# Embedding rows of three batches: indirect reads in place of one-hot products

**Trace summary.** One profiled execution on the slowest core, in us unless ns is written; L12 is line 12 of the kernel. 1 busy time (PEld: TensorE's weight loads), 2 busy tenths in 40 slices (PEclk: granted clock), 3 DMA queues, 4 the chain that ended last, 5 costly groups with the idle time before them and its releaser, 6 DMA issues.

```text
span 296.2 us, 5879 instructions
## 1 busy us (share of the span) xinstructions
PE 270.6 (91%) x1645; PEld 229.9 (78%) x1646; DVE 212.1 (72%) x603; ACT 169.2 (57%) x352; POOL 162.7 (55%) x204
## 2 busy tenths in 40 slices
PE   6768999989989999998999999999899899999991
PEld 2457987768656777777998989899789799999980
DVE  8899999967995767622556899876988945545540
ACT  2554889997769659488615846314344444543530
POOL 8328999999999522268351542417047433334233
PEclk9999999999999999999999999999999999999997
DMA  4283000000000003011335260223035532322110
GB/s 117 44 241 121 2 1 1 2 0 0 0 2 1 0 3 102 6 64 45 108 97 170 39 232 28 80 71 134 2 94 163 149 78 72 78 63 53 48 53 0
DMA packets 18299, 19.02 MB, mean 64 GB/s; under 512 B 5658, under 2 KB 15383, under 8 KB 18210
## 3 DMA queue, kind: packets, MB, share of 16 engines
q1 hardware_dynamic: 16338, 13.96, 17.7%
q0 software_dynamic: 1936, 4.76, 4.4%
HBM read 13.75 MB, written 6.04 MB: 67 GB/s over the span
## 4 chain that ended last, share of the span: by engine, by line
PE 47%; DVE 11%; ACT 4%; issue 2%; POOL 1%; ACTq 0%; DVEq 0%
PE ps L1614 40%; PE ps L1981 3%; DVE hidT L1560 1%; PE ps L1760 1%; DVE e L1465 1%; DVE xB L1371 1%; ACT xB L913 1%; PE ps L1869 1%; DVE e1r L1460 1%; DVE base L1423 1%; PE ps L1870 1%; ACT hidT L1097 1%; PE ps L1671 1%; ACT e1r L999 0%; PE ps L1672 0%
## 5 line engine op out<-in xcount | busy, mean ns | idle before, releaser
L1210 DVE SCALAR_TENSOR_TENSOR acc<-ps,convw,acc 128x511 f32<-128x511 f32 (+2 forms) x60 | 44.3, 746 | 4.2 <-ACT acc L854 2.6
L1614 PE MATMUL ps<-e1r,rT 128*128 (+1 forms) x190 | 37.5, 343 | 1.8 <-DVE rT L1454 1.8
L1614 PE MATMUL ps<-e,hidT 128*128 x228 | 37.0, 311 | 0.1
L1614 PEld LDWEIGHTS ps<-e1r,rT 128*128 128x128 f32 (+1 forms) x190 | 30.4, 189 | 6.7 <-issue 2.2
L707 POOL DMA_INDIRECT sorted_rows<-xB,posi x16 | 18.4, 1150 | 30.8 <-DVE posi L1405 26.8
L1614 PEld LDWEIGHTS ps<-e,hidT 128*128 128x128 f32 x228 | 32.9, 190 | 1.1 <-issue 0.9
L1614 PE MATMUL ps<-m,xch 128*128 128x196 f32 x192 | 33.2, 330 | 0.0
L1614 PEld LDWEIGHTS ps<-m,xch 128*128 128x128 f32 x192 | 31.7, 190 | 0.1
L782 POOL DMA_INDIRECT out_h<-acc,ids x19 | 19.0, 998 | 22.6 <-DVE acc L1574 21.9
L1614 PE MATMUL ps<-rT,m1r 128*128 128x512 f32 x120 | 29.9, 402 | 0.0
L1026 ACT CAST rT<-ps 128x128 fp32r<-128x128 f32 x19 | 5.0, 265 | 42.8 <-PE ps L1870 42.8
(11 more groups left out here) (267 smaller groups left out, 644.4 us busy)
## 6 DMA issues: line engine op xcount, KB each, us to landing
BCz<-in_L_ffn_W SPq DMA_DIRECT2D x4, 576.0 KB, 6.1
acc<-sorted_rows SPq DMA_DIRECT2D x19, 98.0 KB, 2.1
acc<-sorted_rows SPq DMA_DIRECT2D x19, 96.0 KB, 2.0
stg<-in_L_ffn_W SPq DMA_DIRECT2D x4, 384.0 KB, 3.3
stg<-in_L_ffn_W SPq DMA_DIRECT2D x8, 192.0 KB, 4.0
sorted_rows<-sorted_rows SPq DMA_DIRECT2D x4, 194.0 KB, 3.3
m<-in_L_attn_mlp_W SPq DMA_DIRECT2D x1, 576.0 KB, 5.2
stg<-in_L_attn_mlp_W SPq DMA_DIRECT2D x1, 384.0 KB, 4.4
```

Source lines behind the costliest of these rows:

```text
L1210: ins = V.scalar_tensor_tensor(acc[:, n % 4, d:S], ps[:, n % 3, 0:S - d], convw[:, n % NCT, k:k + 1], acc[:, n % 4, d:S], ALU.mult, ALU.add)
L1614: return T.matmul(o, l, r, start=start, stop=stop)
```

**Old kernel.**

| | us |
|---|---|
| median of 3 runs | 298.48 (297.8 to 299.39) |
| the profiled execution | 297.99 |
| its span | 296.2 |
| PE busy | 270.6 (91%) |
| DVE busy | 212.1 (72%) |
| ACT busy | 169.2 (57%) |
| POOL busy | 162.7 (55%) |

**Task.**

```python
rows = jnp.clip(rows, 0, MAX_ROWS - 1)      # MAX_ROWS 100
cols = jnp.clip(cols, 0, MAX_COLS - 1)      # MAX_COLS 200
h = jnp.concatenate([row_emb_W[rows], col_emb_W[cols]], axis=-1)
h = h + attn_ref(layernorm(h), ...)   # rmsnorm, in_proj, conv, scan, out_proj, then rmsnorm, W1, gelu, W2
h = h + ffn_ref(layernorm(h), ...)    # gate, argmax, one expert of 4
```

**Patch.** Only the first batch is still looked up with one-hot products. PE now also multiplies slices of the positions with a unit vector, which gives each token's two table indices on its own partition (32 columns in PSUM); DVE copies them to `idx` as integers. For batches 1 to 3 POOL issues two indirect reads for each tile (128 rows of 96 floats each, 24 reads in all) that write into `h0`. All eight of batch 1 and six of batch 2 stand in POOL's order as the diff shows. DVE writes the normalised rows of all batches; those of batches 1 to 3 follow the convolutions of steps 0, 3 and 5, and the statistics of batches 2 and 3 those of steps 1 and 3. POOL takes the powers of each batch in two instructions.

```diff
+            def gather(b, t):
+                m = b * TB + t
+                for k, (table, w) in enumerate(((a["L0_tok_row_emb_W"], slice(0, DH)),
+                                                (a["L0_tok_col_emb_W"], slice(DH, D)))):
+                    g.indirect_dma_start(out=h0[:, m, w], out_offset=None, in_=table,
+                                         in_offset=bass.IndirectOffsetOnAxis(idx[:, k, t, b:b + 1], 0)
+                                         ).then_inc(h0_loaded[b], 16)
...
-            for b in range(NB):
-                ...
-                g.tensor_tensor(rstd2[:, b], var2[:, b], mhalf[:, 0:2 * TB].rearrange("p (a t) -> p a t", a=2),
-                                ALU.pow).then_inc(s["rstd_ready"], 1)
-                normalise(b)
+            pool.wait_ge(s["idx_ready"], 1)
+            for t in range(TB):
+                gather(1, t)
+            pow_first(0)
+            for t in range(TB - 1):
+                gather(2, t)
+            pow_first(1)
+            gather(2, TB - 1)
+            for t in range(TB):
+                gather(3, t)
+            pow_first(2)
+            pow_first(3)
...
# VectorE
+            dve.wait_ge(s["idx_psum"], 1)
+            V.tensor_copy(idx[:].rearrange("p k t b -> p (k t b)"), ps[:, 6, 0:2 * TB * NB]).then_inc(s["idx_ready"], 1)
...
             one_hot(0)
-            one_hot(1)
             first_stats(0)
-            one_hot(2)
-            first_norm()
+            first_norm(0)
...
             u_lo(0)
             first_stats(1)
-            one_hot(3)
-            first_stats(2)
             for step in range(NB * NCT):
                 conv(step)
-                if step == 0:
-                    first_stats(3)
+                if step in NORM_STEPS:            # {0: 1, 3: 2, 5: 3}
+                    first_norm(NORM_STEPS[step])
+                if step in STATS_STEPS:           # {1: 2, 3: 3}
+                    first_stats(STATS_STEPS[step])
...
# TensorE
             bc_index(0)
-            bc_index(1)
-            warm(3).then_inc(s["warm_done"], 1)
+            for k in range(2):
+                for t in range(TB):
+                    w = (k * TB + t) * NB
+                    last = mm(ps[:, 6, w:w + NB], rc[:, k, t * P:(t + 1) * P], pick[:, :, 0])
+            last.then_inc(s["idx_psum"], 1)
+            warm(4)
             pe.wait_ge(s["tabs_ready"], 1)
             look_up(0)
-            bc_index(2)
-            look_up(1)
-            bc_index(3)
...
             turn_u(0)
-            look_up(2)
...
             project_xbc(0)
             project_xbc(1)
-            look_up(NB - 1)
-            pe.wait_ge(s["h0_copied"], 2 * NB)
+            pe.wait_ge(s["h0_copied"], 2)
             project_z(0)
```

More of the change, by code:

```diff
@@ L173, in build @@
             bcb = early("bcb", [P, 2, S], BF16)
+            idx = early("idx", [P, 2, TB, NB], I32)
             onehot = early("onehot", [P, 2, 3, S], BF16)
@@ L285, in build @@
             e1_last_split b1_hi b1_lo b1_split ddiag_ready dummy_ready tokpos_ready tabs_ready idx_bc_ready bcb_ready
-            onehot_ready warm_ready warm_done h0_ready h0_copied var_ready rstd_half rstd_ready nmr_ready first_u_ready u_ready uT_psum
+            onehot_ready warm_ready idx_psum idx_ready h0_second h0_third h0_fourth h0_ready h0_copied var_ready rstd_half rstd_ready nmr_ready u_ready uT_psum
             uT_copied uT_split xbc_psum tap_ready conv_done silu_done z_psum z_copied xtok_psum xtok_copied
@@ L295, in build @@
         s = {n: sem(n) for n in names}
+        h0_loaded = (None, s["h0_second"], s["h0_third"], s["h0_fourth"])
         slot_loaded = (s["loaded_even"], s["loaded_odd"])
@@ L325, in build @@
         XTOK_STEPS = {5: 0, 6: 1, 7: 2, 8: 3, 10: 4, 11: 5, 12: 6, 13: 7, 16: 8, 17: 9, 18: 10, 19: 11}
+        NORM_STEPS = {0: 1, 3: 2, 5: 3}
+        STATS_STEPS = {1: 2, 3: 3}
         SCAN0 = 14
@@ L547, in _, with pow_first @@
             pool.wait_ge(s["m1_zero"], 1)
[L549 to L558, removed]
-            for b in range(NB):
-                pool.wait_ge(s["var_ready"], b + 1)
[L562 to L565, removed]
-                g.tensor_tensor(rstd2[:, b], var2[:, b], mhalf[:, 0:2 * TB].rearrange("p (a t) -> p a t", a=2),
-                                ALU.pow).then_inc(s["rstd_ready"], 1)
-                normalise(b)
+            def gather(b, t):
[5 more added lines that the diff above has]
+                                         ).then_inc(h0_loaded[b], 16)
+            def pow_first(b):
+                pool.wait_ge(s["var_ready"], b + 1)
+                g.tensor_tensor(rstd2[:, b, 1], var2[:, b, 1], mhalf[:, 0:TB], ALU.pow).then_inc(s["rstd_half"], 1)
+                g.tensor_tensor(rstd2[:, b, 0], var2[:, b, 0], mhalf[:, 0:TB], ALU.pow).then_inc(s["rstd_ready"], 1)
+            pool.wait_ge(s["idx_ready"], 1)
[10 more added lines that the diff above has]
+            pow_first(3)
             def dt_in(gr):
@@ L800, in bc_copy @@
                 act.wait_ge(s["idx_bc_ready"], b + 1)
-                if b >= 2:
-                    act.wait_ge(s["onehot_ready"], b - 1)
                 A.copy(bcb[:, b % 2], ps[:, 2 * (b % 2) + 1, :]).then_inc(s["bcb_ready"], 1)
@@ L820, in _ @@
             bc_copy(0)
-            bc_copy(1)
             def win_hi(k):
@@ L832, in _ @@
             win_hi(0)
-            bc_copy(2)
             win_hi(1)
-            h0_copy(2)
-            h0_copy(3)
-            bc_copy(3)
             u_hi(0)
-            h0_copy(4)
-            h0_copy(5)
             act.wait_ge(s["ld_conv"], 32)
@@ L932, in _ @@
             tap(1)
-            h0_copy(2 * NB - 2)
-            h0_copy(2 * NB - 1)
             for n in range(NB * NCT):
@@ L1158, in one_hot @@
                 dve.wait_ge(s["idx_bc_ready"], b + 1)
[L1159 to L1162, removed]
                 V.tensor_scalar(onehot[:, q, 0, :], ps[:, 2 * q, :], part[:, 0:1], None, ALU.is_equal)
@@ L1177, in first_stats @@
             def first_stats(b):
-                dve.wait_ge(s["h0_copied"], 2 * b + 2)
+                if b:
+                    dve.wait_ge(h0_loaded[b], 32 * TB)
+                else:
+                    dve.wait_ge(s["h0_copied"], 2)
                 norm_stats(h0, b, mv)
@@ L1184, in first_stats, with first_norm @@
                                 ).then_inc(s["var_ready"], 1)
-            def first_norm():
-                dve.wait_ge(s["rstd_half"], 1)
+            def first_norm(b):
+                dve.wait_ge(s["rstd_half"], b + 1)
+                if b >= 2:
+                    dve.wait_ge(s["uT_psum"], b - 1)
                 for t in range(TB):
-                    last = V.tensor_scalar(u[:, 0, t, :], h0[:, t, 0:D], mv[:, t, 0:1], rstd2[:, 0, 1, t:t + 1],
+                    m = b * TB + t
+                    last = V.tensor_scalar(u[:, b % 2, t, :], h0[:, m, 0:D], mv[:, m, 0:1], rstd2[:, b, 1, t:t + 1],
                                            ALU.subtract, ALU.mult)
-                last.then_inc(s["first_u_ready"], 1)
+                last.then_inc(s["u_ready"], 1)
             def negative_mean(b):
@@ L1637, in bc_index @@
                 q = b % 2
-                if b >= 2:
-                    pe.wait_ge(s["bcb_ready"], b - 1)
-                    pe.wait_ge(s["onehot_ready"], b - 1)
                 mm(ps[:, 2 * q, :], pick[:, b, :], rc[:, 0, :])
@@ L1675, in turn_u @@
             def turn_u(b):
-                pe.wait_ge(s["u_ready" if b else "first_u_ready"], max(b, 1))
+                pe.wait_ge(s["u_ready"], b + 1)
                 if b:
@@ L1789, in sum_gate @@
             def sum_gate():
-                pe.wait_ge(s["bcb_ready"], NB)
                 mm(ps[:, 3, 0:NE], ones[:], rawA[:, 0:NE], stop=False)
```

**After the run.** New time over old: 1.041, so slower.

The changed kernel takes 311.06 us (median of 4 runs, 310.74 to 312.14), the kernel before 298.94 us (median of 4): 12.1 us more, a ratio of 1.041 with a 95% interval of 1.038 to 1.044. The time lies outside the range that was forecast. The profiled execution took 312.14 us, with a span of 310.4 us; it is the slowest of the four.

The account below looks back on a forecast made before the run. It took nearly full PE, DVE and POOL from 30 to 40 us, after a chain through POOL's power, as the bound; 4.5 - 2.3 + 5.6 - 3 = 4.8, with late landings 5.5 us slower: 304.0 us, range 299.5 to 309.5.

Parts of the forecast that it names:

- the first step: POOL, ahead of the first power: eight indirect reads end between 17.9 and 20.3, so all that follows starts 4.5 us later.
- The two costs in the sum: The forecast's added times: 4.5 us for the later start behind POOL's reads, 5.6 us for more work in DVE's loop.
- the two terms that were to give 5.3 us back: The forecast's subtracted times: 2.3 us for PE's last look-up removed, 3 us absorbed by idle time downstream.
- Eight reads delay the first power and all behind it by 3 to 5.5 us, say 4.5: POOL: batch 1's reads, estimated at an indirect store's cost, end at 17.9 to 20.3; the power had begun at 14.90.
- the upper bound: POOL's first eight reads: the late end of their range, 20.3, which makes all that follows 5.5 us later.
- The last look-up gives back 2 to 2.5 us: PE, between projections: the removed look-up at 24.15 held PE about 2.5 us with its waits; counted as 2.3 us back.
- VectorE's loop grows by 5.6 us: DVE's already full loop takes three more normalisations of 1.25 us and the third batch's statistics, about 1.9 us.
- POOL's later decay work starts some 7 us later: POOL pays 23 to 31 us of reads for 12.0 us of passes, beginning only 5 us earlier; decay work 7 us later.
- Idle time downstream absorbs about 3 us: Behind the delayed stretch: idle time of the engines should take up about 3 us of the added delay.
- Late landings among the weight loads, some 0.7 us: Indirect reads landing late among the weight loads: an unitemised addition that takes the sum from 4.8 to 5.5 us slower.
- 4.5 - 2.3 + 5.6 - 3: The forecast's sum: later start, last look-up given back, DVE's loop additions, idle time absorbing; 4.8 us before late landings.

**Why the prediction was wrong.**

The direction held, and so did the first step, that reads in POOL's order delay all that follows. The size did not: 4.8 to 5.5 us were forecast, 12.1 us were measured. The two costs in the sum came out at 12.3 us in place of 10.1, and the two terms that were to give 5.3 us back gave 0.4.

**Main cause.** The indirect reads of the embedding rows cost POOL 1.25 us each (0.95 busy and 0.30 of issue), and 24 of them stand in its order from 10.4 to 44.6 us, between the powers -1/2 of the variances, for which every batch's normalisation waits. With the reads replaced by plain loads, and all else of the change kept, the kernel took 302.9 us in place of 311.1: the reads made 8.2 of the 12.1 us, and by the traces some 2 us of these lie at the very end of the execution. With batch 1's eight alone replaced it took 306.7 us. The kernel without reads still takes 3.6 us more than the kernel before beside it (299.3 us). The three normalisations on VectorE alone, put into the kernel before, cost 1.9 us of median (298.8 to 300.7); most of the other 1.7 us is, by the traces, TensorE at a granted clock of 0.55 to 0.60 from 44 to 48 us, after it had stood 1.94 us for VectorE; no run held this clock up.

Point by point:

- *Eight reads delay the first power and all behind it by 3 to 5.5 us, say 4.5.* Right in kind, and the upper end was true: the power went from 14.90 to 20.45 us, the first normalisation from 15.99 to 21.53. The reads ran at exactly the spacing of the indirect stores in the old trace, so the upper bound should have been the estimate. But this start is not the only hold. With the first power moved ahead of the last four reads of batch 1, the first normalisation came 5.0 us earlier and the time was 311.4 us, no better, since the next batches' rows and powers then stood just as late.
- *The last look-up gives back 2 to 2.5 us.* This step failed: from the first normalisation to the first convolution only 0.42 us came back, and the first convolution came only 0.42 us earlier than before in the kernel without any reads. TensorE's look-ups had been filling its waits. Without them it had 1.69 us of work between 10 and 21 us in place of 7.53, the granted clock was 0.50 from 21 to 30 us (1.2 GHz), and the first two projections took 4.63 us in place of 2.59. The convolution waited 1.57 us for them through ScalarE. How much of the lost 2 us is due to the clock alone was not isolated. That the array's clock is 1.2 GHz when cold and 2.4 GHz when warm is also the rule of the Trainium skill (TensorE: Matmul & The Clock Gate, Part 1). The trace agrees, with 1.00 before and 0.50 after in the same stretch.
- *VectorE's loop grows by 5.6 us.* Nearly right for the work: three normalisations and one set of statistics are 5.2 us by the rows. What was left out is that this loop and POOL's line of reads wait for each other: the third batch's power came at 44.66 us, right behind the last read, and VectorE stood 1.21 us for it, plus 0.20 us for data. The stretch grew by 6.8 us.
- *POOL's later decay work starts some 7 us later.* Its terms, 23 to 31 us of reads for 12 us of passes and a start 5 us earlier, give 6 to 14 us; it started 10.6 us later (50.75 us in place of 40.13). But no other engine waited for POOL between VectorE's split of the turned rows of batch 2 and its first mask of the decays, in any of the seven traces, so this delay is not what passed on.
- *Idle time downstream absorbs about 3 us.* This step failed outright, and it is the largest miss. The waits of 0.68 and 1.95 us ahead of VectorE's last convolutions before the first mask are in the new trace unchanged, 12.4 us later, because ScalarE, for which VectorE waits there, is just as late. The mask follows ScalarE's table load ahead of the logarithm of the time steps (46.11 us before, 58.49 after) by 20.0 to 20.1 us in every trace. With the normalisations alone moved to VectorE, VectorE was 4.6 us late at the split of batch 2 but ScalarE only 2.8 us at this load, and the mask 2.9 us. In the changed kernel they were 11.9, 12.4 and 12.4 us late: TensorE had stood 2.95 us for VectorE, its granted clock was 0.50 from 50 to 56 us, two projections took 2.47 and 2.48 us in place of 1.42 and 1.41, and ScalarE waited 1.89 and 0.98 us for TensorE. With the first power moved ahead, the second of these projections took 1.50 us, and the mask came 1.2 us earlier with VectorE's split unchanged. No run held the clock up here, so its share is read from traces and not measured by itself.
- *Late landings among the weight loads, some 0.7 us.* Hidden in the changed kernel: reads landed 3.5 us after issue (up to 6.2), and VectorE waited 0.2 us.

In place of 4.5 - 2.3 + 5.6 - 3 the terms were 5.54 - 0.42 + 6.81 - 0 = 11.93 us, which is the lag that the traces show at the split of batch 2 (44.60 and 56.53 us) and again at the first gate reduction (158.82 and 170.75 us). One term was missing from the sum: behind the last issue of an indirect store the changed kernel needs 2.0 us more to its end (7.4 and 5.4 us), as do the two variants of it that keep all 24 reads (the first power moved ahead; TensorE kept busy). The changed kernel without reads and the kernel before with VectorE's normalisations need 5.5 us. The profiled spans are therefore 14.2 us apart. That 11.93 us lies so close to the 12.1 us between the medians is partly chance, as the profiled execution of the changed kernel is its slowest.

**What to carry to other kernels.**

The landing of an indirect read can be hidden (VectorE waited 0.2 us for data here), but the engine that issues it pays for each one: count 1.25 us of GpSimd for each instruction of 128 rows, as measured here, and look at what stands behind it in GpSimd's order, above all small results on which the whole pipeline waits. An engine's idle time downstream absorbs a delay only if the engine that it waits for there is not delayed as well; a shift that hits both passes to the end whole. Work taken off an engine that was filling its waits gives back little, and on TensorE it can cost the clock of what follows; so can a wait of TensorE for another engine's added work.

**What was not expected of the hardware.**

- Kept busy for 10.27 of 11 us at full clock, TensorE still dropped to a granted clock of 0.50 from 26 to 30 us, after a stretch of 5 us with 1.65 us of work.
- The issue gap of 0.30 us between two indirect instructions on POOL stands before reads as before stores, so that a row of them runs at 1.25 us, a quarter of which is no busy time in the profile.
- The end of the execution grew with the number of indirect reads at its start, over 250 us earlier: from the start of the last issue to the end of the span it took 5.4 to 5.5 us without reads, 6.8 us with 16 and 7.4 to 7.5 us with 24. The cause stays open.
